# A two-layer transformer kernel: expert plan with one tile per partition, router steps moved, results and next input by other ways

**Profiler page.** How to read it: one execution, slowest core, us unless ns; L and a number is a source line. 1 busy time by engine, 2 the same in 40 slices (tenths; PEclk the granted TensorE clock), 3 DMA queues, 4 the chain that set the end, 5 groups by cost and what they waited for, 6 DMA issues and landing times.

```text
span 1213.4 us, 29180 instructions
## 1 busy us (share of the span) xinstructions
PE 1031.1 (85%) x10030; PEld 693.5 (57%) x10030; DVE 804.4 (66%) x1978; ACT 606.3 (50%) x1758; POOL 440.2 (36%) x375
## 2 busy tenths in 40 slices
PE   1768999998788999987798999987779999985993
PEld 1444666666444767665455666755435776764652
DVE  7637576676667667676775667676785767676442
ACT  1532556555443555655533555655525565552552
POOL 3404622502334441503443351422355153230452
PEclk9888999998898999999898999999899999997997
DMA  8940000000000000000000000000030000000225
GB/s 133 231 186 9 2 2 2 2 2 19 12 1 10 1 2 2 2 2 21 11 1 10 2 2 2 2 8 15 10 104 11 2 2 2 2 19 14 73 69 165
DMA packets 44658, 35.43 MB, mean 29 GB/s; under 512 B 21857, under 2 KB 37417, under 8 KB 44481
## 3 DMA queue, kind: packets, MB, share of 16 engines
q1 hardware_dynamic: 37952, 26.97, 8.5%
q0 software_dynamic: 2272, 4.69, 1.2%
q10 hardware_dynamic: 4272, 1.70, 0.5%
HBM read 17.24 MB, written 16.45 MB: 28 GB/s over the span
## 4 chain that ended last, share of the span: by engine, by line
PE 59%; DVE 21%; issue 9%; SPq 5%; DMA 3%; ACT 1%; DVEq 1%; POOL 0%; ACTq 0%; POOLq 0%
PE bank L1412 45%; PE bank L1459 11%; DVE probT L823 3%; SPq L530 3%; DVE nmax L900 2%; DVE arena L1047 2%; SPq L534 2%; PE bank L1526 1%; DVE og L849 1%; PE bank L1520 1%; DMA results<-arena 1%; DVE x L851 1%; DMA arena<-results 1%; DVE nmax L897 1%; PE bank L1738 1%
## 5 line engine op out<-in xcount | busy, mean ns | idle before, releaser
L1274 ACT ACTIVATE prob<-bank,nmax 128x128 f32<-128x128 f32 (+3 forms) x512 | 263.3, 528 | 115.1 <-DVE nmax L900 73.2
L1412 PE MATMUL bank<-arena 32*128 32x384 f32 (+3 forms) x3328 | 268.6, 460 | 22.4 <-DVE arena L1047 22.4
L900 DVE TENSOR_REDUCE nmax<-bank 128x1 f32<-128x128 f32 (+2 forms) x384 | 171.9, 503 | 122.6 <-PE bank L1412 122.6
L1412 PEld LDWEIGHTS bank<-arena 32*128 32x128 f32 x3328 | 153.8, 192 | 107.1 <-issue 46.6
L1459 PE MATMUL bank<-cst,prob 128*128 128x128 f32 x1280 | 179.8, 283 | 29.2 <-ACT prob L1274 11.5
L1459 PEld LDWEIGHTS bank<-cst,prob 128*128 128x128 f32 x1280 | 147.9, 145 | 60.1 <-ACT prob L1274 35.7
L1230 ACT ACTIVATE probT<-bank 128x512 f32<-128x512 f32 x176 | 101.8, 599 | 154.6 <-PE bank L1459 154.6
L662 POOL TENSOR_TENSOR og<-og 128x512 f32<-128x512 f32 x16 | 20.2, 1262 | 370.7 <-DVE og L849 297.9
L823 DVE COPY probT<-bank 128x512 f32<-128x512 f32 x144 | 96.0, 683 | 23.1 <-PE bank L1459 23.1
L1412 PE MATMUL bank<-probT,arena 128*32 128x128 f32 x2560 | 88.7, 280 | 23.7 <-DVE probT L823 23.7
L1274 ACT ACTIVATION_READ_ACCUMULATOR prob<-bank,nmax 128x1 f32 x512 | 104.9, 205 | 0.0
(11 more groups left out here) (335 smaller groups left out, 1785.1 us busy)
## 6 DMA issues: line engine op xcount, KB each, us to landing
lists<-rows SPq DMA_DIRECT2D x17, 520.0 KB, 6.3
arena<-lists SPq DMA_DIRECT2D x39, 65.0 KB, 1.8
shared<-ext_dram SPq DMA_DIRECT2D x8, 256.0 KB, 10.6
arena<-results SPq DMA_DIRECT2D x8, 256.0 KB, 6.0
x_all<-x SPq DMA_DIRECT2D x5, 256.0 KB, 2.0
xs<-x_next ACTq DMA_DIRECT2D x4, 256.0 KB, 3.2
shared<-L_ffn_kernel_gating_EDF SPq DMA_DIRECT2D x8, 128.0 KB, 2.6
shared<-L_ffn_kernel_up_EDF SPq DMA_DIRECT2D x8, 128.0 KB, 2.6
```

Of the source, the lines that this page charges most:

```text
L900: ins = dve.tensor_reduce(nmax[:, r, k:k + 1], bank[r][:, c0:c0 + w], AX_X, ALU.max, negate=True)
L1274: ins = act.activation(prob[:, r, c0:c0 + w], bank[r][:, c0:c0 + w], ACT.Exp, bias=nmax[:, r, k:k + 1], accum_out=sums[:, g % 2, a, q, r:r ...
L1412: return pe.matmul(out, l, r, start=start, stop=stop, skip_group_check=True)
```

**Old kernel.**

| what | value |
|---|---|
| profiled execution, its own time | 1215.16 us |
| span of its trace | 1213.4 us |
| granted TensorE clock, mean | 0.951 |
| busy: PE / DVE / ACT / POOL | 1031.1 / 804.4 / 606.3 / 440.2 us |
| chain of waits: PE / DVE / issue / SP queue / DMA | 59 / 21 / 9 / 5 / 3 % |
| first tile load issued, last tile's results landed (chain) | 1114.18, 1197.64 us |
| VectorE instruction on 128x4 values | 0.15 to 0.18 us |

**Reference program.**

```python
x = L0_attn_x                                    # (4, 512, 128)
xn = _layernorm(x)
x = x + _L0_attn_ref(xn, ...) + _L0_ffn_ref(xn, ...)     # FP4-quantised FFN
xn = _layernorm(x)
x = x + _L1_attn_ref(xn, ...) + _L1_ffn_ref(xn, ...)     # 16 heads, three branches; 8 experts, top 2
...
weights_BTX, indices_BTX = jax.lax.top_k(probs_BTE, TOP_K)      # TOP_K = 2, E = 8
norm_weights_BTX = jax.nn.softmax(weights_BTX, axis=-1)
...
fuse_BTEF = jax.nn.silu(gating_BTEF) * jnp.einsum('BTD,EDF->BTEF', x, kernel_up_EDF)
down_BTED = jnp.einsum('BTEF,EFD->BTED', fuse_BTEF, kernel_down_EFD)
out_BTD = jnp.einsum('BTED,BTE->BTD', down_BTED, full_weights_BTE)
```

**Patch.** Five parts. Router and front steps get other places in VectorE's windows, and the two row copies of ScalarE move to groups 1 and 2. The transposed next x (`XQ`, `cXQ`) and the load of the Silu table go from the batch's end into its last window. The plan is computed with tile i on partition i (8 values on each) instead of 40x8 on all, and is then turned by TensorE into a row. The tile loop has 12 slots, and the last batch's projection stands ahead of the first tile. The second results are read back by ScalarE's queue.

```diff
-SLOTS, OUTS = 8, 6
+SLOTS, OUTS = 12, 6
 EXTRA = {
     "pe": {...
-           (3, 2): [("S", "POS")], (3, 3): [("PV", "XN")]},
+           (3, 2): [("S", "POS")], (3, 3): [("PV", "XN")], (3, 4): [("T0", "XQ")]},
     "dve": {...
-            (1, 0): [("C0", "R5 F3")], (2, 0): [("C0", "R9 R10 F8 F11 F12")], (3, 0): [("C0", "R14 R15")], (3, 1): [("M3", "R17 R18 F13")],
-            (3, 2): [("M3", "cPOS F14 F15")], (3, 3): [("C0", "F16 F17")], (3, 4): [("C3", "F18 F19")]},
+            (1, 0): [("C0", "R5 F3")], (1, 4): [("C3", "F8 F11 F12")], (2, 0): [("C0", "R9 R10")], (2, 4): [("C3", "R14 F13")],
+            (3, 0): [("C0", "R15 F14")], (3, 1): [("M3", "R17 R18")], (3, 2): [("M3", "cPOS F15")], (3, 3): [("C0", "F16 F17")],
+            (3, 4): [("C3", "F18"), ("M3", "F19")]},
-    "act": {(0, 0): [("E3", "cKS")], (1, 1): [("C1", "pexp")], (2, 1): [("C1", "wexp")], (3, 0): [("E3", "rows0 rows1")],
-            (3, 3): [("C1", "cXN")]},
+    "act": {(0, 0): [("E3", "cKS")], (1, 1): [("C1", "pexp")], (2, 1): [("C1", "wexp")], (1, 0): [("E3", "rows0")], (2, 0): [("E3", "rows1")],
+            (3, 3): [("C1", "cXN")], (3, 4): [("C0", "silu cXQ")]},
 END = {
-    "pe": "PV- XQ REP1 REP0 AV2-",
+    "pe": "PV- REP1 REP0 AV2-",
-    "act": "cf cPV- cXQ",
+    "act": "cf cPV-",
...
                 elif kind == "cPOS":
-                    st.link(dve.tensor_tensor(place[:, :, :], ps[:, 0:TT * E].rearrange("p (t e) -> p t e", t=TT), list_at[:, :, :], ALU.add))
+                    dve.tensor_tensor(place[:, :, :], ps[:, 0:TT * E].rearrange("p (t e) -> p t e", t=TT), list_at[:, :, :], ALU.add).then_inc(s["ring_dve"], 1)
...
-                    ins = dve.tensor_copy(pause[:, :], ident[:, 0:1])
+                    return
...
-            pl.link(dve.tensor_tensor(pairs[:, :, :], to(at, E), by(upto[:, :], TILES + 1), ALU.is_ge))
-            pl.link(dve.tensor_reduce(tile_expert[:, :], pairs[:, :, :], AX_X, ALU.add))
+            pl.link(dve.tensor_scalar(behind[:, :], upto[:, :], lane_f[:, :], None, ALU.is_le))
+            dve.tensor_reduce(tile_of[:, 0:1], behind[:, :], AX_X, ALU.add)
...
+            dve.scalar_tensor_tensor(plan_f[:, 0:1], tile_of[:, 0:1], float(TOKENS), tile_of[:, 2:3], ALU.mult, ALU.add).then_inc(s["plan_made"], 1)
...
+            dve.wait_ge(s["plan_turned"], 1)
+            dve.tensor_copy(plan[0:1, :], bank[1][0:1, 0:2 * P]).then_inc(s["plan_ready"], 1)
...
-                for k in range(TOP):
-                    sp.dma_start(outcome[:, k, b, :], of[:, k, b, :]).then_inc(s[f"sum_in{b}"], 16)
+                sp.dma_start(outcome[:, 0, b, :], results_of[:, 0, b, :]).then_inc(s[f"sum_in{b}"], 16)
...
+            for b in range(B):
+                act.dma_start(outcome[:, 1, b, :], results_of[:, 1, b, :]).then_inc(s[f"sum_in{b}"], 16)
...
+            pe.wait_ge(s["plan_made"], 1)
+            for j in range(2):
+                ins = pe.transpose(bank[1][0:1, j * P:(j + 1) * P], plan_f[:, j:j + 1], ident)
+            ins.then_inc(s["plan_turned"], 1)
...
+            project_tail(B)
             pe.wait_ge(s["plan_ready"], 1)
-            pe.wait_ge(s["wall_in"], 16 * 3 * E)
             turn_rows(0)
-            project_tail(B)
             turn_rows(1)
```

More of the change, by code:

```diff
@@ L158, in operations @@
     out["end"] = list(keys(END[engine], NG, 0))
-    for x in END[engine].split():
-        if x in ("XN", "XQ", "cXN", "cXQ"):
-            out["end"].insert(END[engine].split().index(x), (x, NG - 1))
     return out
@@ L373, in program @@
         lane = sb("lane", [P, 1], I32)
+        lane_f = sb("lane_f", [P, 1])
+        spare_i = sb("spare_i", [P, TILES], I32)
+        spare = sb("spare", [P, TILES])
+        full_i = sb("full_i", [P, TOKENS // P], I32)
+        full = sb("full", [P, TOKENS // P])
+        used = sb("used", [P, TILES])
+        unused = sb("unused", [P, TILES])
+        count, tiles_of, upto, first_of, mine, behind, gone = (sb(f"plan{i}", [P, E]) for i in range(7))
+        per = sb("per", [P, E, TOKENS // P])
+        pairs = sb("pairs", [P, E, E])
         pool_pause = sb("pool_pause", [P, 1])
@@ L394, in program @@
         tile_y = carve(2, [P, OUTS, D])
[L395 to L410, removed]
+        plan_f = carve(2, [P, 2])
+        plan = carve(2, [P, 2 * P]).bitcast(I32)
+        tile_of = carve(2, [P, 4])
+        left = carve(2, [P, P])
+        result_at = carve(2, [P, TILES]).bitcast(I32)
         total = carve(2, [P, B, TT * D])
@@ L421, in program @@
             s_ready max_ready exp_done p2_ready p2_scaled inv_ready coef_ready og_ready rows_ready rows_free slots_ready lists_clear lists_done
-            seen_ready tail_ready plan_ready at_ready turned_in xt_ready eg_ready esg_done fuse_ready ht_turned ht_ready dn_ready y_ready
+            seen_ready tail_ready plan_made plan_turned plan_ready left_ready left_spread spread_read at_ready turned_in xt_ready eg_ready esg_done fuse_ready ht_turned ht_ready dn_ready y_ready
             dve_step dve_front dve_group dve_end x1_done pool_step sum_ready""".split()
@@ L479, in values_out @@
             return (to[:, a, 0:3:2, :] if WINDOWS[u][1][0] == a else to[:, :, q, :]), cols
+        results_of = results[0:TOP * TOKENS, :].rearrange("(k p b n) d -> p k b (n d)", k=TOP, p=P, b=B)
+        AFTER_XQ = READS["act"] - READ["XQ", NG - 1][1]
         LISTS_CLEAR, LISTS_BATCH = 16 * LISTS // (8 * P), 16 * TOP * TT
@@ L549, in tile_load @@
                     sp.wait_ge(s[f"y_out{(i - SLOTS) % OUTS}"], 16 * ((i - SLOTS) // OUTS + 1))
-                first = sp.value_load(plan[0:1, 0, i:i + 1], min_val=0, max_val=LISTS - P)
+                first = sp.value_load(plan[0:1, i:i + 1], min_val=0, max_val=LISTS - P)
                 sp.dma_start(tile_row[:, i % SLOTS, :], lists[bass.ds(first, P), :]).then_inc(s[f"tile_in{i % SLOTS}"], 16)
@@ L565, in _ @@
                 sp.wait_ge(s[f"y_out{j}"], 16 * len(range(j, TILES, OUTS)))
-            of = results[0:TOP * TOKENS, :].rearrange("(k p b n) d -> p k b (n d)", k=TOP, p=P, b=B)
             for b in range(B):
-                for k in range(TOP):
-                    sp.dma_start(outcome[:, k, b, :], of[:, k, b, :]).then_inc(s[f"sum_in{b}"], 16)
+                sp.dma_start(outcome[:, 0, b, :], results_of[:, 0, b, :]).then_inc(s[f"sum_in{b}"], 16)
             for b in range(B):
@@ L589, in _ @@
             pool.memset(rows[:, :, :, :], 0.0).then_inc(s["pool_init"], 1)
+            pool.iota(spare_i[:, :], pattern=[[P, TILES]], base=TOP * TOKENS, channel_multiplier=1)
+            pool.iota(full_i[:, :], pattern=[[P, TOKENS // P]], base=0, channel_multiplier=0)
             pool.iota(lane[:, :], pattern=[[1, 1]], base=0, channel_multiplier=1).then_inc(s["pool_init"], 1)
@@ L865, in copies @@
                 elif kind == "cPOS":
-                    st.link(dve.tensor_tensor(place[:, :, :], ps[:, 0:TT * E].rearrange("p (t e) -> p t e", t=TT), list_at[:, :, :], ALU.add))
+                    dve.tensor_tensor(place[:, :, :], ps[:, 0:TT * E].rearrange("p (t e) -> p t e", t=TT), list_at[:, :, :], ALU.add).then_inc(s["ring_dve"], 1)
+                    dve.wait_ge(*read(("POS", g), b))
                     st.link(dve.tensor_tensor(places[:, :, :, :].rearrange("p k t e -> p k (t e)"), chosen[:, :, :, :].rearrange("p k t e -> p k (t e)"),
@@ L996, in _ @@
             dve.wait_ge(s["pool_init"], 12)
+            dve.tensor_copy(lane_f[:, :], lane[:, :])
+            dve.tensor_copy(spare[:, :], spare_i[:, :])
+            dve.tensor_copy(full[:, :], full_i[:, :])
             dve.tensor_scalar(list_at[:, :, :], bc(iota[:, 0:E].rearrange("p (a e) -> p a e", a=1), [P, TT, E]), float(TOKENS), None, ALU.mult)
-            DVE_STEPS = 64
+            DVE_STEPS = 63
             with dve.Fori(0, B) as b:
@@ L1140, in _ @@
             to = lambda x, n: bc(x.rearrange("p (n a) -> p n a", a=1), [P, x.shape[-1], n])
-            full = steps[:, 0:TOKENS // P]
-            at = steps[:, P:P + TILES + 1]
             dve.wait_ge(s["turned_in"], 1)
-            dve.tensor_scalar(full, iota[:, 0:TOKENS // P], float(P), None, ALU.mult)
-            dve.tensor_copy(at[:, 0:KEEP], iota)
-            dve.tensor_scalar(at[:, KEEP:], iota[:, 0:TILES + 1 - KEEP], float(KEEP), None, ALU.add)
             pl.link(dve.tensor_copy(count[:, :], bank[0][:, 0:E]))
-            per = pairs[:, 0:TOKENS // P, :].rearrange("p a b -> p (a b)").rearrange("p (e k) -> p e k", e=E)
@@ L1149, in _ @@
[L1149 to L1152, removed]
-            pl.link(dve.tensor_tensor(upto[:, :], first_of[:, :], tiles_of[:, :], ALU.add))
-            pl.link(dve.tensor_tensor(pairs[:, :, :], to(at, E), by(upto[:, :], TILES + 1), ALU.is_ge))
@@ L1173, in _ @@
-            pl.link(dve.tensor_scalar(spare[:, :], at, float(P), lane_f[:, :], ALU.mult, ALU.add))
-            pl.link(dve.tensor_scalar(spare[:, :], spare[:, :], 1.0 / (TOP * TOKENS), 1.0, ALU.mult, ALU.add))
```

(51 more changed lines are left out.)

**Predicted.** The kernel was taken as a serial weave of TensorE and VectorE in four batches, then a tail. Batches near +2.5 us each (+10 us) and tail -5 us gave +5 us: 1220 us, range 1206 to 1231 us.

**Outcome.** Change in run time: +1.7%.

The changed kernel takes 1236.29 us (median of four runs, 1235.19 to 1238.38) beside 1215.8 us before (median of four runs, one more than stands above): a ratio of 1.0173, 95% interval 1.0152 to 1.0194, so 20.5 us slower. The profiled execution has a span of 1234.6 us.

The account below looks back on a forecast made before the run.

Parts of the forecast that it names:

- ten lost in the batches: Four batches: work put between two copies and at the batch's end costs near +2.5 us a batch, +10 us.
- The other way that was weighed: Moved work falls into TensorE's waiting time; batches level or gain half a microsecond each: 1208 us; chance of faster 0.29.
- the three front steps F8, F11, F12: End of group 1, between VectorE's two transposed-block copies: eleven small instructions add some 2.1 us before the values' product.
- R14 and F13: End of group 2, between the same two copies: router step some 0.85 us, front step 1.11 us, slack turned into path.
- Front steps gone from the start of group 2: Start of group 2: taking the front steps away gives back about 1.8 us.
- F14 at the start of group 3: Start of group 3: a router step leaves, this longer front step with a 0.67 us reduction comes: +0.6 us.
- the shorter slot computation: VectorE's work in the batches: a shorter slot computation gives back 0.6 us.
- the later F19: VectorE's work in the batches: this front step, placed behind the maxima, gives back 0.6 us.
- The table load and the copy of the next x at the batch's end: Batch's end, where VectorE already waits 2.35 us: both cost more than the leaving transpose saves, about +1 us.
- Sum: -5 us: Tail: shorter plan about -1, earlier output projection -1.7, issues on another queue -1.3, twelve slots at most -1 us.
- twelve slots: Tail's tile loop: twelve slots gain at most 1 us, since TensorE was nearly full there.
- its issues: Tail: four of eight issues of 0.43 us move to another queue, -1.3 us.

**Why the prediction was right in sign and wrong in size.**

The forecast was 1220 us, 5 us slower, with a range up to 1231: ten lost in the batches, five gained in the tail. The kernel took 1236.3 us, 20.5 us slower. Slower was right, by the mechanism named; the batches' loss was sized at less than half (26 us in the trace). The other way that was weighed, work that falls into time which TensorE waits anyway, did not come: TensorE's wait grew from 0.49 to 2.76 us.

**Main cause.** VectorE's steps of router and next input now stand between the two copies C3 and C2 in the last window of groups 1 and 2, and TensorE's product with the values waits for C2. With these steps back in their old places, and all else as in the change, the kernel took 1209.3 us, 3.9 us under the kernel before; the steps alone, put into the kernel before, made it 26.8 us slower. The place is what costs, not the work: the same steps a few copies later in the same windows, beside the next group's scores, took 1213.6 us, level with the kernel before.

**The step that failed: "the three front steps F8, F11, F12 (eleven small instructions, some 2.1 us)", taken as the whole price of their place, and R14 and F13 likewise.** The delay itself was sized well: TensorE's wait in that window went from 0.49 to 2.76 us, 2.3 us. What was missing is what TensorE did afterwards: the sum put the clock behind the new gap at nothing. In six of the eight windows the granted clock behind that gap fell to a mean of 0.86 (part of the stretch at the 1.2 GHz level; 1.00 in all eight before), and 32 products that take 1.08 us took 1.74. That adds 1.7 us to the 2.0 to 2.3 of the delay: group 1 took 50.3 us where it took 46.4. Over the eight windows that is some 17 us of delay and 10 of clock, of which some 5 came back at the start of group 2: about the 21.8 us that groups 1 and 2 lost. Two idle products put into the gap, which take away no wait, kept the clock at 1.00 there and gave back 7.1 us over the kernel (medians; 10.3 by the ratio), 10.4 in groups 1 to 3 of the trace. The Trainium skill (page "TensorE: Matmul & The Clock Gate", section "What's actually happening") says that the clock follows how busy the array has lately been; the trace agrees, 0.86 behind the gap and 1.00 with the gap filled. Why two of the eight windows kept full clock behind the same gap was not settled. A sign of the price stood in the trace before the change: in the last window of group 3 the kernel before had two front steps between the same copies, a wait of 2.83 us, and a mean clock of 0.81 over that window in all four batches.

**Front steps gone from the start of group 2: "gives back about 1.8 us"; F14 at the start of group 3: "+0.6 us".** From the first maxima of group 2 to its last window the trace shows 1.3 us less in batch 0 (35.7 us, was 37.0). Group 3 as a whole lost nothing: 195.1 us against 199.1 in four batches, 1.0 a batch where 0.6 net was forecast. But this agreement is luck: in the three batches whose last window now kept full clock the group took 48.2 to 48.5 us (49.4 to 49.9 before), and in the fourth, at the lower clock as before, 50.0 (49.9). So the gain is the clock, which the forecast did not price. What kept the clock up there is open: with the moved steps a few copies later TensorE's wait in that window was the same 2.32 us, and the clock fell in all four batches. F14, the shorter slot computation and the later F19 were not run by themselves.

**The table load and the copy of the next x at the batch's end: "about +1 us".** Right in mechanism, too small: the three crossings (from the last group of a batch to the first of the next) lost 9.6 us. The transpose of the coefficients started 3.24 us behind the reciprocal of the sums instead of 1.85, 1.4 us later. Behind that wait of 2.02 us the next batch began at a mean clock of 0.76, 0.88 and 0.76 at the three crossings (1.00, 0.88 and 1.00 with the load taken out, 1.00 at all three before). And the early load saved nothing inside the loop: the table was loaded again ahead of the next batch's first gate. Without the early Silu instruction the kernel took 1226.6 us, 7.0 us less than with it, and the crossings between batches fell from 377.1 to 368.8 us, next to 367.5 before.

The Trainium skill (page "ScalarE activation tables: per-element evaluation and per-set limits", section "Table sets in the compiler and the runtime") says that table loads are placed block by block; the trace agrees, with four loads at each of two places, the early Silu instruction and the first gate of the next batch, and the loop's body beginning between them. The page "ScalarE: Activation LUTs" of the Trainium skill, section "What ACT_TABLE_LOAD costs", gives 1283 ns and a drain of about 1380 ns on top; the trace agrees on 1.28 us, but shows the next activation 1.29 us behind the load's start, and the one ahead of the load ending 0.02 us before it, with no such drain.

**The tail: "Sum: -5 us".** Measured -4.8, made up otherwise, so the match of the sum is luck. The plan gained 0.8 us and the first expert product came 1.2 us earlier in all, not 2.7: with the projection out of the way, the chain waits there for the second tile's load (landing at 1144.99, the product at 1146.00). The tile loop gained 3.1 us where at most 1 was allowed for twelve slots, since TensorE was taken to be nearly full there: it had stood idle 4.3 us of the loop, and after the change 1.0. No run has the slots alone. The stretch behind the last scatter gained 2.1 us instead of 1.3; its issues gained 1.4 us (2.4 from the last landing to the last issue, now 1.0), as forecast. Against that, the last batch's table load cost 1.5 us.

The two causes account for all of the loss: with the steps back and without the early load the kernel took 1203.0 us, 10.2 us under the kernel before, and the two single gains (24.4 and 7.0) add up to the joint one (30.7) within the scatter of the runs.

**What to carry to other kernels.**

Work moved on an engine with spare time is judged by the instruction that stands right behind it and who waits for that one; two microseconds ahead of a copy that TensorE waits for cost nearly four a batch in group 1, and the same steps a few copies behind it left groups 1 and 2 at 377.8 us in four batches, level with the 377.4 at their old places. Price a new gap on TensorE with the lower clock behind it, and look at the granted clock stretch by stretch rather than over the span: the kernel with the steps later had a mean of 0.938, as low as the changed one's 0.937, and took 20 us less. A table load that is placed early must be checked in the trace for being the only one.

**What the runs showed of the hardware.**

A single wait of TensorE of 2.5 to 2.8 us, in a stream that was busy before and after, was followed by a stretch at half clock in six cases of eight. The length of the wait alone does not decide it: behind a wait of 2.32 us at one place the clock fell in one batch of four in the changed kernel, and in four of four with the steps a few copies later. Products that nobody needs, 1.88 us of them in the gap, made the kernel faster by 7.1 us (medians), 10.3 by the ratio. A function's table that was loaded at the end of a loop's body was loaded once more at the beginning of the next round.
